# Mask loads in rows of 16 KB of source in place of 4 KB, in a two-layer graph attention kernel on 8 cores

### Which function is being tuned?

```python
def gat(h, adj, W, a):                       # layer 0; layer 1 has h @ W.T
    Wh = h @ W
    a1, a2 = a[:64], a[64:]
    e = leaky_relu((Wh @ a1)[:, None] + (Wh @ a2)[None, :], 0.2)
    scores = where(adj > 0, e, -9e15)
    return elu(softmax(scores, axis=1) @ Wh)

h = maximum(layernorm(x), 0)
x = x + gat(h, adj, L0_gnn_W, L0_gnn_a)
h = maximum(layernorm(x), 0)
x = x + gat(h, adj, L1_gnn_W, L1_gnn_a)      # (8192, 64) float32
```

### What does the change do?

The DMA call of the mask loads gets another limit on the length of a row at the source. In one load each partition reads 8 x 512 int32 in one piece, 16,384 bytes. Before, that piece is cut into four rows of 4096 bytes; after, it is one row.

```diff
                 source = adj[g // OG][j][g % OG]
                 semaphore, _ = load_sem(n)
-                pool.dma_start(load_tile(n).bitcast(FP8), source, max_dma_last_dim=4096).then_inc(semaphore, 16)
+                pool.dma_start(load_tile(n).bitcast(FP8), source, max_dma_last_dim=16384).then_inc(semaphore, 16)
```

### Where does the old version spend its time?

How to read it: one execution, slowest core, us unless ns; L and a number is a source line. 1 busy time by engine, 2 the same in 40 slices (tenths; PEclk the granted TensorE clock), 3 DMA queues, 4 the chain that set the end, 5 groups by cost and what they waited for, 6 DMA issues and landing times. The chain is left out here.

```text
span 1019.3 us, 24347 instructions; the slowest of 8 cores (1000.5 to 1019.3 us)
## 1 busy us (share of the span) xinstructions
PE 717.0 (70%) x9562; PEld 663.1 (65%) x9562; DVE 883.0 (87%) x1785; ACT 648.6 (64%) x1192; POOL 609.6 (60%) x672
## 2 busy tenths in 40 slices
PE   1115566883978878786879787878787877787932
PEld 0104455773967768776868686777776777787832
DVE  1125679996689999999999999999999999999976
ACT  1023567782774876867777777777777777777530
POOL 2236675652566665757575757575757575767440
PEclk9997879997889899999999999999999999999965
DMA  6949999002899899999999999999999999999300
GB/s 47 95 36 92 93 95 75 6 3 26 65 84 85 68 86 84 79 87 80 89 80 90 82 89 83 88 80 90 81 88 84 85 86 88 82 88 84 37 1 13
DMA packets 86262, 73.24 MB, mean 72 GB/s; under 512 B 20608, under 2 KB 86144, under 8 KB 86144
## 3 DMA queue, kind: packets, MB, share of 16 engines
q0 software_dynamic: 67584, 67.12, 83.7%
q1 hardware_dynamic: 18560, 4.53, 2.7%
HBM read 272.70 MB, written 0.26 MB: 268 GB/s over the span
## 5 line engine op out<-in xcount | busy, mean ns | idle before, releaser
L756 PE MATMUL acc<-G,a 128*128 128x130 f16 x7168 | 608.3, 236 | 176.8 <-DVE a L965 118.4
L756 PEld LDWEIGHTS acc<-G,a 128*128 128x128 fp8e4 x7168 | 493.4, 102 | 219.0 <-DVE a L965 115.8
L588 ACT ACTIVATE a<-srow,bigd 128x512 uint8<-128x512 f32 x768 | 492.3, 711 | 12.4 <-PE acc L756 11.5
L424 POOL TENSOR_TENSOR a<-ring,a 128x256 uint32<-128x256 uint32 x168 | 181.9, 1083 | 212.3 <-DVE a L951 199.9
L951 DVE TENSOR_TENSOR a<-ring,a 128x256 uint32<-128x256 uint32 x336 | 208.6, 630 | 16.9 <-ACT a L588 7.9
L934 DVE TENSOR_SCALAR a<-srow,negd 128x512 uint8<-128x512 f32 x256 | 166.2, 649 | 0.0
L756 PE MATMUL acc<-G,ring 128*128 128x130 f16 x896 | 156.3, 220 | 0.0
L959 DVE TENSOR_TENSOR entries<-entries,ring 128x1024 uint32<-128x1024 uint32 x112 | 156.1, 1394 | 0.0
L965 DVE TENSOR_TENSOR a<-ring,a 128x256 uint32<-128x256 uint32 x168 | 98.1, 584 | 0.0
L380 POOL DMA_DIRECT2D ring<-adj x112 | 89.5, 799 | 4.5 <-POOL small L448 4.1
L774 PE MATMUL accL<-G,a1L 128*128 128x130 f16 x512 | 77.0, 229 | 19.3 <-issue 13.6
(11 more groups left out here) (141 smaller groups left out, 818.8 us busy)
## 6 DMA issues: line engine op xcount, KB each, us to landing
ring<-adj POOLq DMA_DIRECT2D x112, 512.0 KB, 13.6
kept<-adj POOLq DMA_DIRECT2D x16, 512.0 KB, 15.8
xin<-x SPq DMA_DIRECT2D x16, 128.0 KB, 12.8
xg<-x SPq DMA_DIRECT2D x16, 128.0 KB, 13.7
out<-ex SPq DMA_DIRECT2D x2, 128.0 KB, 2.2
wstack<-W_of SPq DMA_DIRECT2D x2, 16.0 KB, 2.1
acols<-a_of SPq DMA_DIRECT2D x2, 0.5 KB, 7.8
wside<-W_of SPq DMA_DIRECT2D x2, 16.0 KB, 8.1
```

Source lines behind the costliest of these rows:

```text
L424: nc.gpsimd.tensor_tensor(u32(a2[:, p % RING]), u32(entries_of(g, k)), u32(a1[:, p % RING]), ALU.subtract).then_inc(a2_pool, 1)
L588: r = nc.scalar.activation(a1[:, p % RING, n * GROUP:(n + 1) * GROUP], srow_of(0, g), ACT.Relu, bias=bigd[0][:, 2 * k + n:2 * k + n + 1], ...
L756: r = nc.tensor.matmul(acc[:, b, first:last], tile.bitcast(FP8), both[:, first:last], start=(k == 0 and n == 0 and first == 0), stop=False ...
```

### How fast was the old version?

| what | value |
|---|---|
| time, median of 3 runs | 1018.33 us (1015.22 to 1022.63) |
| the profiled execution's span | 1019.3 us (cores 1000.5 to 1019.3 us) |
| VectorE (DVE) busy | 883.0 us, 87% |
| TensorE matmul (PE) busy | 717.0 us, 70% |
| ScalarE (ACT) busy | 648.6 us, 64% |
| GpSimd (POOL) busy | 609.6 us, 60% |
| mask load issues on GpSimd | 128, 799 ns mean for those of the ring |
| HBM read | 272.70 MB, 268 GB/s over the span |
| mean granted TensorE clock | 0.927 on the slowest core |

### What was predicted before the run?

The prediction took VectorE to bound the long stage, with the change felt only in the start: 1018.3 + 5 (x tiles delayed) - 3 (fewer packets) = 1020 us, no change, range 1003 to 1048 us.

### Faster or slower?

Change in run time: +0.7%.

The changed kernel takes 1027.24 us, the median of 6 runs (1024.9 to 1028.23), beside 1019.52 us for the kernel before on the same chips (1015.22 to 1022.63). The ratio is 1.007, with a 95% interval of 1.0046 to 1.0094: slower by 0.7%. The profiled execution has a span of 1026.0 us on its slowest core, core 7 (cores 1010.8 to 1026.0 us).

A forecast was written before the change was run, and what follows sets the result against it.

The forecast's parts named there:

- a loss of 5 us: In the start, x tiles wait behind longer mask packets, but the mask queue drains and total engine work is unchanged: 5 us.
- a gain of 3 us: Set against the loss in the start: 3 us gained from fewer packets.
- VectorE binds the long stage: From 230 to 960 us VectorE is busy 702.45 of 730 us (96%); removing ring waits gives at most 7.8 us.
- The packets: Mask loads: about 144 packets a load, 9 on each engine, of up to 0.8 us each, in place of 528.
- A load's time: Mask loads, 6.7 us each before: the bytes stay, so the time is unchanged within a few per cent.
- each x packet waits behind a packet four times as long: In the start, if the two queues take turns packet by packet, small x packets wait behind mask packets four times as long.
- the mask queue drains meanwhile: In the start, the mask queue gets only one load for each x tile, so it drains; loss put at 5 us.
- The strongest way to slower: In the start, x tiles wait out both queued mask loads: 45 us over 14 steps, 1063 us; slower by over 1%: 0.33.
- A cheaper issue on GpSimd is worth nothing by itself: In the long stage, cheaper mask-load issues gain nothing by themselves, as the stage doesn't wait for GpSimd.

### Why was the prediction nearly right?

The forecast was 1020 us and no change. Measured were 1027.24 us, 0.7% slower (1.0046 to 1.0094), inside the stated range and inside 1%. It came out as the difference of two terms, and both were too small: a loss of 5 us that measured 17.0 us, and a gain of 3 us that measured 6.4 us, both in the mean over the cores. That the time still fell within 1% of the forecast is in part luck, as the two errors pull against each other, and the loss is small beside the whole time.

The main cause of the loss: the DMA engines serve the queue of the mask loads and the queue of the x tiles by turns, one packet each (217 and 217 packets in the same 10 us), and an x tile of 33 packets on each engine now finds only 9 turns in a mask load. It waits until the queued mask loads are through. The 16 x tiles pace the start, and the last of them was reduced at 156.7 us in place of 139.7 us, in the mean over the cores. With long rows in the first 21 loads alone the kernel took 1.6% longer (ratio 1.0159); with long rows in the later loads alone it was 0.8% faster (0.9923); with all rows long and the x tiles issued on the mask queue, just ahead of each mask load, the last x tile was reduced at 135.7 us and the kernel took 1008.76 us (one run) beside 1023.86 us. There an x tile also had 3 packets on each engine in place of 33, so that run shows that long rows as such do no harm, and not which of the two remedies helped. That the number of packets of an x tile counts is shown by the kernel with short mask rows and x tiles in twice as many packets: it took 1037.49 us (one run) beside 1023.86 us, with the last x tile at 154.7 us.

Point by point:

- That VectorE binds the long stage was right: it is busy for 704.85 of 730 us there after the change, and 702.45 us before.
- The packets were right (144 a load, 9 on each engine). A load's time was put as unchanged within a few per cent; it fell by 6%, from 6.7 to 6.3 us of each engine.
- That each x packet waits behind a packet four times as long was right. The step that failed came next: the prediction held that the mask queue drains meanwhile and the work is the same, and so put the loss at 5 us. It does drain, but then the engines stand still. GpSimd issues one mask load a step, the steps wait for x, and x waits for the mask loads. Between 75 and 175 us the DMA share was 0.95 to 1.02 on the eight cores before and 0.81 to 0.90 after. The same work with holes in it took 17.0 us longer, not 5 us. Equal total work was taken for equal time in a loop in which the two transfers feed each other.
- The strongest way to slower that was named, each x tile 6.5 us later and 45 us in all, had the mechanism but counted every tile. Only about every second one is caught: once the mask queue is empty, two x tiles come in together, and the next lands 4.3 us after its issue. Of the 112 x tiles that the eight cores issue after their first two, 44 landed within 8 us after the change, and 10 before. So 7 waits of up to 20.3 us stand where there were 13 of up to 14.7 us.
- The gain was put at 3 us and measured 6.4 us in the long stage. "A cheaper issue on GpSimd is worth nothing by itself" is doubtful at least: the issue became 0.21 us shorter, and the mask cuts on VectorE took 3.7 us less in all in the mean over the cores, as 66 of a core's 336 ring cuts were over 600 ns long beside a cut of GpSimd in place of 78 (such a cut takes about 415 ns with GpSimd idle). The kernels with long rows in the later loads had 728.4 to 731.2 us in this stage and 66 to 68 such cuts, those with short rows 735.1 to 739.3 us and 78. That the rows cause it is shown; how much of it is the issue and how much the faster transfers is not.

Here the Trainium skill bears on the main cause: "DMA: Bandwidth & Descriptors", in "Queues, rings and completion order", states the round robin at packet granularity, and this case's equal counts agree with it. Nothing above is worked out from that page.

### What carries over to other kernels?

Where two queues share the DMA engines, count turns and not only bytes: here the transfer with many small packets got one for each packet of the other queue, so longer rows in the bulk loads starved the small loads beside them, though the bulk loads themselves got faster. If the small load paces the loop that issues the bulk loads, the delay comes back as idle DMA time; look for a DMA share that falls where it was full. Long rows are worth having once no small transfer is urgent, or with the small ones ahead of them on the same queue and in few packets: here that gave 0.8% and 1.5% (the latter one run) where the plain change lost 0.7%.

### What did the runs show of the hardware?

- Two queues that both have work alternated packet by packet at every packet length of these runs: 217 and 217 in 10 us, with mask packets of about 0.7 us (93.7% of 160 us / 217) beside x packets of 256 bytes, and 439 and 439 in 6 us with x packets of 128 bytes. When one has nothing the other goes on alone: 667 x packets beside 30 of the mask queue in 2 us.
- GpSimd's issue of a cast load depends only weakly on its packets: 799 ns with 528 of them and 588 ns with 144, so (799 - 588) / 384 = 0.55 ns a packet, and by extrapolation, an estimate, some 500 ns that don't depend on them. Packets aren't all, though: the issue of an x tile on GpSimd, without a cast and with 48 packets, took 845 ns.
- The same 128 KB x tile comes as 528 packets when SyncE issues it and as 48 when GpSimd does.
- The x tiles of the second layer, on the same queue as those of the start, land 22.6 us after issue in place of 13.7 us in the median (core 7 after, core 0 before), and cost nothing: no engine waits for them in either trace.
